# Plan of the expert blocks, down weights and the last sum of an attention and mixture-of-experts kernel rearranged

### What does this kernel compute?

```python
L_q = exterior((x_bigram @ W1_q).reshape(B, T, H, 4), (x_bigram @ W2_q).reshape(B, T, H, 4))   # 6 numbers a head
L_k = exterior((x @ W1_k).reshape(B, T, H, 4), (x @ W2_k).reshape(B, T, H, 4))
attn = softmax(causal(einsum('bqhc,bkhc->bhqk', L_q, L_k @ J6.T) * 6 ** -0.5))
x = layernorm(x + einsum('bhqk,bkhd->bqhd', attn, x @ W_v + b_v).reshape(B, T, D) @ W_o + b_o)
top2 weights of softmax(x @ w_router) over 8 experts, made to sum to 1
y = sum over the two experts of weight * ((silu(x @ w_gate[e]) * (x @ w_up[e])) @ w_down[e])
x = layernorm(x + y)            # B, T, D, H = 4, 4096, 1024, 16; hidden 1408
```

### What does the change do?

- The count and the plan of the items (about 20 small VectorE operations) are done at the end of the first block; the second block begins with the gathers of the rows, and the loads of the second weight chunk are issued after the eighth gather.
- The down weights are copied to bf16 in DRAM by 32 DMAs of GpSimd's queue, one at every 16th step of attention; the second block loads them from there by SyncE's queue.
- Side pieces of attention are moved to the steps at which a new head pair's first AV product is issued; the work on a key and query piece on VectorE is cut in two.
- In the last rows the normalisation of a row stands before the second projection of the next one.
- In the last sum ScalarE does 512 columns of a row and VectorE 512, where it was 768 and 256, and the statistics of a batch are taken during the batch before.

```diff
+WD_STEP = 72
...
+        pos = [lo + (hi - lo) * i // len(seq) for i in range(len(seq))]
+        starts = [step_no(g, p, 0) + LAG for p in range(8) if lo <= step_no(g, p, 0) + LAG < hi]
+        fixed = {}
         for i, x in enumerate(seq):
-            at_step[lo + (hi - lo) * i // len(seq)].append(x)
+            if x[0] == "kq" and starts:
+                b = min(starts, key=lambda s: abs(s - pos[i]))
+                if b not in fixed.values() and all(b > fixed[m] for m in fixed):
+                    fixed[i] = b
+        for b in starts:
+            if b not in fixed.values():
+                i = min((i for i in range(len(seq)) if i not in fixed), key=lambda m: abs(pos[m] - b))
+                if all((b > fixed[m]) == (i > m) for m in fixed):
+                    fixed[i] = b
+        for i, b in fixed.items():
+            pos = [min(s, b) if m < i else max(s, b) if m > i else b for m, s in enumerate(pos)]
+        for s, x in zip(pos, seq):
+            at_step[s].append(x)
     final = []
     for pair in range(32):
-        n = last_step(pair) + LAG + 5
+        n = last_step(pair) + LAG + 6
...
         if kind == "kq":
-            at_step["rn"][min(n + 3, SIDE_STEP["turn", i, 0])].append(i)
-            at_step["lk"][min(n + 3, SIDE_STEP["turn", i, 0])].append(i)
+            at_step["ex"][n + 1].append(i)
+            at_step["rn"][min(n + 4, SIDE_STEP["turn", i, 0])].append(i)
+            at_step["lk"][min(n + 4, SIDE_STEP["turn", i, 0])].append(i)
...
-PAIR_END = {last_step(i) + LAG + 1: i for i in range(31)}
+PAIR_END = {last_step(i) + LAG + 2: i for i in range(31)}
...
+                if n >= WD_STEP and (n - WD_STEP) % 16 == 0 and (n - WD_STEP) // 16 < NCOL * NE:
+                    q, e = divmod((n - WD_STEP) // 16, NE)
+                    g.dma_start(out=wdb_h[q][:, e, :], in_=wd_h[q][:, e, :]).then_inc(wdb_in, 16)
...
+            te.wait_ge(ranked, NSLOT)
+            te.matmul(pS[0][:, 0, 0:8], cst[:, 128:256], maccb[:], start=True, stop=True).then_inc(count, 1)
...
+            def exterior_rest(j):
...
+                for j in AFTER["ex"][n]:
+                    exterior_rest(j)
...
-                if kind == "xh":
+                if kind == "wo" and k and t > LATE:
+                    norm_rows(t - 1)
+                    split_late(t - 1)
+                if kind == "xh" and t == NSLOT - 1:
                     norm_rows(t)
                     split_late(t)
                 take_side(x)
...
+            v.wait_ge(count, 1)
+            v.tensor_copy(plan.n_t[:], pS[0][:, 0, 0:8])
...
-            def load_down(q, e):
-                if q % 2 == 0:
-                    g.dma_start(out=WB[1][:, e, :], in_=wd_h[q][:, e, 0:2048]).then_inc(wd_in[0], 16)
-                    if q:
-                        g.dma_start(out=WE[:, e, :], in_=wd_h[q][:, e, 2048:2816]).then_inc(wd_in[0], 16)
-                else:
-                    g.dma_start(out=WB[0][:, e, :], in_=wd_h[q][:, e, 0:2048]).then_inc(wd_in[1], 16)
-                    g.dma_start(out=WF[:, e, :], in_=wd_h[q][:, e, 2048:2304]).then_inc(wd_in[1], 16)
-                    g.dma_start(out=XT[:, e, 7, :], in_=wd_h[q][:, e, 2304:2816]).then_inc(wd_in[1], 16)
-
             rows = g.to_reg(NE * 2048 - 1)
+            for k in range(4):
+                g.memset(xg[k][:], 0.0)
+            g.drain()
             visits = g.to_reg(2 * NSLOT * 128 - 1)
-            load_gu(1)
-            g.wait_ge(planned, 1)
-            g.wait_ge(zeroed, 1)
             for i in range(NI):
                 if i >= 4:
                     g.wait_ge(row_t, i - 3)
...
                                      bounds_check=rows, oob_is_err=False).then_inc(row_in[i % 4], 16)
+                if i == 7:
+                    load_gu(1)
             g.wait_ge(row_t, NI)
             g.wait_ge(metad, NI)
             for c in range(2, NHC):
                 load_gu(c)
-                if c == NSPILL + 2:
-                    for k in range(NT):
-                        g.wait_ge(spill[k], 16 * (NQUAD * NSPILL // NT))
-                    for e in range(NE):
-                        g.dma_start(out=WE[:, e, :], in_=wd_h[0][:, e, 2048:2816]).then_inc(wd_in[0], 16)
-            g.wait_ge(gu, LASTC)
-            for e in range(NE):
-                load_down(0, e)
-            g.wait_ge(gu, NQUAD * NHC)
             for q in range(NCOL):
                 for i in range(NI):
                     m = q * NI + i
-                    if q < NCOL - 1 and i % 4 == 0 and i < 32:
-                        if i == 0 and q:
-                            g.wait_ge(y_mm, NI * q)
-                        load_down(q + 1, i // 4)
                     g.wait_ge(y_sb, m + 1)
                     g.indirect_dma_start(ybuf_h[q], bass.IndirectOffsetOnAxis(ap=dest[:, i:i + 1], axis=0),
                                          ys[m % NY][:], None, bounds_check=visits,
...
+            def load_down(q, e):
+                if q % 2 == 0:
+                    sy.dma_start(out=WB[1][:, e, :], in_=wdb_h[q][:, e, 0:2048]).then_inc(wd_in[0], 16)
+                    if q:
+                        sy.dma_start(out=WE[:, e, :], in_=wdb_h[q][:, e, 2048:2816]).then_inc(wd_in[0], 16)
+                else:
+                    sy.dma_start(out=WB[0][:, e, :], in_=wdb_h[q][:, e, 0:2048]).then_inc(wd_in[1], 16)
+                    sy.dma_start(out=WF[:, e, :], in_=wdb_h[q][:, e, 2048:2304]).then_inc(wd_in[1], 16)
+                    sy.dma_start(out=XT[:, e, 7, :], in_=wdb_h[q][:, e, 2304:2816]).then_inc(wd_in[1], 16)
+
...
+            sy.wait_ge(wdb_in, 16 * NCOL * NE)
+            for e in range(NE):
+                sy.dma_start(out=WE[:, e, :], in_=wdb_h[0][:, e, 2048:2816]).then_inc(wd_in[0], 16)
+            sy.wait_ge(gu, LASTC)
+            for e in range(NE):
+                load_down(0, e)
             for j in range(NQUAD):
                 w = 128 * quad_items(j)
                 sy.wait_ge(gu, LASTC + j + 1)
                 sy.dma_start(out=XT[:, j, 0:NSPILL, 0:w],
                              in_=hsp_h[:, :, j * 512:j * 512 + w].rearrange("c p n -> p c n")).then_inc(back[j], 16)
+            for q in range(1, NCOL):
+                for e in range(NE):
+                    if q > 1:
+                        sy.wait_ge(y_mm, NI * (q - 1) + 3 * e)
+                    elif e:
+                        sy.wait_ge(y_mm, 3 * e)
+                    load_down(q, e)
...
-            te.matmul(pN[:, 0:8], cst[:, 128:256], maccb[:], start=True, stop=True).then_inc(count, 1)
-            te.wait_ge(planned, 1)
...
-            for b in range(4):
+            def inverse_stds(b):
                 s.wait_ge(stat, b + 1)
                 s.activation(lnv[:, 4 * b:4 * b + 4], mv[:, 4 * b:4 * b + 4, 1], AF.Ln, bias=epsb[:, 0:1], scale=1.0)
                 s.drain()
                 s.activation(rst[:, 4 * b:4 * b + 4], lnv[:, 4 * b:4 * b + 4], AF.Exp, bias=0.0, scale=-0.5)
                 s.drain().then_inc(rstd, 1)
-                s.wait_ge(out_v, 4 * b + 4)
+
+            inverse_stds(0)
+            for b in range(4):
+                s.wait_ge(neg, b + 1)
                 for t in range(4 * b, 4 * b + 4):
-                    s.activation(og[:, t, 0:768], R[:, t, :], AF.Identity, bias=lnv[:, t:t + 1],
+                    if t == 4 * b + 2 and b < 3:
+                        inverse_stds(b + 1)
+                    s.activation(og[:, t, 0:512], R[:, t, 0:512], AF.Identity, bias=lnv[:, t:t + 1],
                                  scale=rst[:, t:t + 1]).then_inc(out_s, 1)
 
         @blk.vector
@@ -1252,48 +1335,6 @@
                 v.tensor_copy(metas[:, i, :], xg[i % 4][:, 1024:1032].bitcast(F32))
...
-            for k in range(4):
-                v.memset(xg[k][:], 0.0)
-            v.drain().then_inc(zeroed, 1)
...
-            for b in range(4):
+            def last_stats(b):
...
+            last_stats(0)
+            for b in range(4):
+                bs = slice(4 * b, 4 * b + 4)
                 v.wait_ge(rstd, b + 1)
                 v.scalar_tensor_tensor(lnv[:, bs], mv[:, bs, 0], -1.0, rst[:, bs], ALU.mult, ALU.mult)
-                v.drain()
+                v.drain().then_inc(neg, 1)
+                if b < 3:
+                    last_stats(b + 1)
                 for t in range(4 * b, 4 * b + 4):
+                    v.tensor_scalar(og[:, t, 512:768], R[:, t, 512:768], rst[:, t:t + 1], lnv[:, t:t + 1], ALU.mult, ALU.add)
                     v.tensor_scalar(og[:, t, 768:1024], tr[:, t, :], rst[:, t:t + 1], lnv[:, t:t + 1], ALU.mult, ALU.add)
-                v.drain().then_inc(out_v, 4)
+                    v.drain().then_inc(out_v, 1)
...
```

More of the change, by code:

```diff
@@ L55, in quad_items, with __init__ @@
     return min(4, NI - 4 * j)
+class Plan:
+    def __init__(self, at):
+        o = A_HR
+        self.n_t = at("n_t", [128, NE], F32, o)
+        self.cmpk = at("cmpk", [128, NE, 16], F32, o + 64)
+        self.blk_t = at("blk_t", [128, NE], F32, o + 640)
```

(117 more changed lines are left out.)

### Where does the old version spend its time?

One profiled execution on the slowest core, in us unless ns is written; L12 is line 12 of the kernel. 1 busy time (PEld: TensorE's weight loads), 2 busy tenths in 40 slices (PEclk: granted clock), 3 DMA queues, 4 the chain that ended last, 5 costly groups with the idle time before them and its releaser, 6 DMA issues. The chain is left out here.

```text
span 1863.6 us, 33009 instructions; the slowest of 8 cores (1838.0 to 1863.6 us)
## 1 busy us (share of the span) xinstructions
PE 1493.5 (80%) x10402; PEld 844.6 (45%) x10402; DVE 692.2 (37%) x1928; ACT 802.4 (43%) x1096; POOL 407.0 (22%) x461
## 2 busy tenths in 40 slices
PE   3877887878888889898986057999999998788770
PEld 2333233322233212222222046899999996566550
DVE  3466566644444433333126523332333221000164
ACT  0144665676667678888970022111111112222223
POOL 1000011210110111111200333111002105777650
PEclk8889698988999978999986557999999999999995
DMA  8411011210110142001000453589997989785567
GB/s 147 68 23 23 2 36 39 58 30 18 29 30 12 40 69 52 30 18 63 13 1 29 91 135 102 99 147 150 158 157 120 157 135 236 144 150 109 129 187 248
DMA packets 88531, 162.29 MB, mean 87 GB/s; under 512 B 13177, under 2 KB 57993, under 8 KB 87984
## 3 DMA queue, kind: packets, MB, share of 16 engines
q0 software_dynamic: 38032, 108.08, 32.8%
q1 hardware_dynamic: 50336, 52.11, 9.2%
HBM read 206.35 MB, written 40.21 MB: 132 GB/s over the span
## 5 line engine op out<-in xcount | busy, mean ns | idle before, releaser
L645 ACT ACTIVATE PT<-pS 128x1024 bf16<-128x1024 f32 (+3 forms) x640 | 540.2, 904 | 230.9 <-PE pS L571 193.7
L1120 PE MATMUL pGU<-W,XT 128*128 x4524 | 552.0, 277 | 51.6 <-issue 47.7
L1120 PEld LDWEIGHTS pGU<-W,XT 128*128 128x128 bf16 x4524 | 435.0, 99 | 142.4 <-issue 88.9
L590 PE MATMUL pAV<-PT,Vs 128*128 128x512 bf16 (+3 forms) x1280 | 382.5, 379 | 81.6 <-DVEq L723 48.7
L571 PE MATMUL pS<-QZ,KT 64*128 64x512 bf16 (+3 forms) x1280 | 246.6, 379 | 31.1 <-ACT PT L645 28.6
L1200 ACT ACTIVATE sG<-pGU 128x512 bf16<-128x512 f32 x110 | 64.5, 587 | 340.8 <-PE pGU L1120 340.8
L571 PEld LDWEIGHTS pS<-QZ,KT 64*128 64x128 bf16 x1280 | 68.0, 94 | 290.5 <-issue 286.8
L590 PEld LDWEIGHTS pAV<-PT,Vs 128*128 128x128 bf16 x1280 | 85.5, 100 | 230.1 <-issue 209.7
L1235 DVE TENSOR_TENSOR hN<-sG,pGU 128x512 bf16<-128x512 bf16 x110 | 74.1, 673 | 277.6 <-ACT sG L1200 277.4
L1063 POOL DMA_INDIRECT ybuf<-ys,dest x156 | 155.1, 994 | 80.8 <-ACT ys L1215 44.0
L1215 ACT ACTIVATE ys<-pGU,wslot 128x256 bf16<-128x256 f32 x156 | 70.1, 474 | 198.8 <-PE pGU L1120 156.6
(11 more groups left out here) (182 smaller groups left out, 1261.5 us busy)
## 6 DMA issues: line engine op xcount, KB each, us to landing
W<-w_gu POOLq DMA_DIRECT2D x88, 512.0 KB, 16.4
W<-w_dn POOLq DMA_DIRECT2D x32, 512.0 KB
xtt<-xt POOLq DMA_DIRECT2D x16, 512.0 KB, 5.2
xqt<-xq SPq DMA_DIRECT2D x16, 512.0 KB, 4.3
out_q<-og SPq DMA_DIRECT2D x16, 512.0 KB, 3.3
hsp<-hT SPq DMA_DIRECT2D x63, 128.0 KB, 9.8
XT<-hsp SPq DMA_DIRECT2D x9, 896.0 KB, 30.1
xfd<-xsc SPq DMA_DIRECT2D x16, 256.0 KB, 2.1
```

The lines of the kernel that those rows point to most:

```text
L590: te.matmul(pAV[i][:, q:512], Vf[:, c:c + 128], PT[n % NPT][:, i, q:512], start=(kc == 0), stop=(kc == 8 * g + 7)).then_inc(av, 1)
L645: s.activation(PT[n % NPT][:, :, q:512], pS[n % 2][:, :, q:512], AF.Exp, bias=0.0, scale=SCALE).then_inc(expd, 1)
L1120: return te.add_instruction(mybir.InstMatmult(name=nc.get_next_instruction_name(), start_tensor_calc=first, stop_tensor_calc=final, tile_s ...
```

### How long did it take before?

| | before |
|---|---|
| median of 3 runs | 1861.27 us |
| profiled execution, own time | 1865.17 us |
| profiled execution, span of the slowest core | 1863.6 us |
| TensorE matmul busy (share of the span) | 1493.5 us (80%) |
| TensorE weight load busy | 844.6 us (45%) |
| VectorE busy | 692.2 us (37%) |
| ScalarE busy | 802.4 us (43%) |
| GpSimd busy | 407.0 us (22%) |
| DMA packets | 162.29 MB, mean 87 GB/s |

### Faster or slower?

Run time went up by 1.1%.

The changed kernel takes 1.0112 times the time of the kernel before, 95% interval 1.0083 to 1.0142: about 21 us more, at 1880 to 1883 us. The profiled execution took 1880.07 us, its slowest core spans 1878.5 us.

What follows compares the result with a forecast made beforehand. TensorE was taken to bound the kernel nearly everywhere. Gains 20 + 8 - 5 + 15 + 5 = 43 us gave 1818 us, between 1775 and 1855; faster by over 2% 0.54, within 2% 0.36, slower 0.10.

Steps and rivals of the forecast that it cites:

- Pair changes: Attention: side pieces in front of 24 of 31 pair changes, 1.6 us each; half of 38 us counted, 20 us gained.
- a piece in front of a pair's first AV product hides the wait for VectorE: Attention: TensorE stands still 48.7 us while VectorE empties the accumulator; a side piece put there fills that wait.
- Copies, the forecast's way to a slower kernel: Attention: 32 down-weight copies, 150 us of queue, delay loads and scatters, a third exposed; about 1895 us, slower 0.10.
- Last rows: Last rows of attention: the changed order of their normalisation gives perhaps 8 us.
- Plan and gathers: Start of second block: first gather gains about 22 us, paid back in the middle of chunk 0; loss of 5 us counted.
- 22 us against 27: Gathers: about 22 us gained at the first gather; the second weight chunk takes 27 us at 154 GB/s in their queue.
- Down projections: Down projections: bf16 weights through SyncE's queue free scatters from cast loads; 24 us possible, 15 counted.
- 1.71 us an item against 1.55: Down projections: products took 1.55 us each undisturbed, 1.71 each for the 117 of the last three columns.
- Last sum: End of the kernel: splitting and overlapping the sum can give only 5 us.
- the output's DMA for the limit: Last sum: the output's 8.4 MB moves at 290 GB/s, taking 29 of the last 34 us.

Runs made afterwards that it cites:

- the four kernels: The kernel before; the kernel after, 1.0112 of its time; after with only the inversion put back, 0.9795; the kernel before with the delay alone, 1.0112.

### Why the kernel became slower, and where the prediction failed

The forecast was 1818 us, a gain of 43 us; measured was a loss of 1.1%, some 21 us. The main cause is one line of the change that the forecast did not price, and that the list of the change does not name: the inversion of a pair's sums on ScalarE (a logarithm and an exponential, 1.05 us each) was moved one step later (the line `PAIR_END`). With that line alone put back, attention (first to last score, median of the eight cores) took 889 us instead of 935 and the kernel 0.98 of the time before (interval 0.963 to 0.996). With the delay of the inversion and of the broadcast behind it alone put into the kernel before, attention rose from 918 to 944 us. That this 0.98 lies beside the forecast's 1818 us (0.977) is luck: attention alone then gains 29 us, and of the other 23 us forecast (8 - 5 + 15 + 5) little came.

- **Pair changes, 20 us counted as gained.** The step "a piece in front of a pair's first AV product hides the wait for VectorE" was right: that wait fell from 48.7 to 15.3 us on core 3. What failed is a term that the forecast put at nothing without a reason, the delay: the pair change was also when ScalarE inverted the sums, in a slot in which it had no score to work on. One step later the two operations stand between exponentials that TensorE needs. TensorE's wait for exponentials rose from 28.6 to 67.7 us, and eats the gain. The wait was moved from VectorE to ScalarE. Without the delay attention gained 28 to 30 us against before, more than the 20 counted, but mostly by another way than the forecast's: on core 5 TensorE stood still only 7 us less (121.2 us after 128.3), and the other 22 us came because the same matmuls took 767.2 us instead of 789.3, at a mean granted clock of 0.92 instead of 0.90. That the size comes near is luck.
- **More than the waits.** The delay cost 45 us of attention, on core 5 51 us (939.1 against 888.4). There the waits for emptied accumulators and for exponentials are 86 us with it and 53 without, but other waits shrank, and TensorE stood still 21 us longer in all (142.4 against 121.2). The remaining 29 us are slower matmuls: the same 4162 took 796.7 us against 767.2. The mean granted clock, made up of stretches at 1.2 and 2.4 GHz, goes with it: 0.89 with the delay and 0.92 without, and 0.90 against 0.95 from 384 to 640 us. The Trainium skill, "TensorE: Matmul & The Clock Gate", section "HAM oscillation — how this bites in real kernels", describes a kernel whose clock falls each time TensorE waits for the next slice of its data. The direction agrees with these rows, but the waits here are short, 71 of 1 us on average for the exponentials. That the added waits lowered the clock is argued from the order of the four kernels (the more standing, the lower the clock), not shown by itself.
- **Copies, the forecast's way to a slower kernel (up to 50 us exposed).** The kernel did become slower, but not in this way: the copies did not make attention long. Without them it took 934 us, with them but with the moves and the delay undone 927, with neither 925. Taking out either the copies or the moves with the delay gave 1.005 of the time before, both out 1.000, with intervals that overlap. In the changed kernel VectorE waits up to 17 us on a core for the bias that GpSimd adds behind DMA issues, without the copies up to 12; whether that is the half per cent stays open.
- **Last rows, 8 us counted.** 0.8 us came (75.2 to 74.4 us). So the place of the normalisation hardly sets the chain of those rows; what does was not looked into, and no run moved the normalisation alone.
- **Plan and gathers, a loss of 5 us counted.** The mechanism held: the loads of the second weight chunk, now behind the eighth gather, hold up the ninth. The first row came 19.2 us sooner and chunk 0 took 18.5 us more, so the two cancel; the forecast had 22 us against 27. From the chain of the kernel after, core 3 (start, length, what):

```profile
1070.93 2.25 POOL W L1096 x4
1075.59 21.88 DMA xg<-xdisp,idx
```

- **Down projections, 15 us counted.** 2.7 us of the median, inside the spread of the cores. The step that failed is the reading of 1.71 us an item against 1.55 as waiting for scatters and weights. Between the items the trace names hardly a wait for data: the gaps end in "issue", that is, TensorE waited for nothing that the profile shows. Core 3, 1545 to 1832 us, before and after:

```profile
PE pGU L1120 <- issue: 47.6, 143, 3.1
PE pGU L1120 <- ACT ys L1215: 3.9, 2, 2.2
```

```profile
PE pGU L1200 <- issue: 49.5, 145, 1.2
PE pGU L1200 <- ACT ys L1293: 1.4, 1, 1.4
```

  The DMA share between 1650 and 1700 us fell from 0.63 to 0.32 and moved little. With the weights loaded and cast by GpSimd's queue again, the copies left out and the rest as changed, the down projections took 262 us against 259. The program loads registers with addresses between the items; that the issue time is these loads is read from it, not tried.
- **Last sum, 5 us counted.** It took 2.4 us more. The forecast took the output's DMA for the limit. Before, it was a loop of ScalarE and VectorE, 6.26 us for four rows on core 1: ScalarE's rows take 3.79 us of it, and 1.86 us it waits for VectorE's part.

```profile
1823.38 3.79 ACT L1225 ACTIVATE og<-R,lnv,rst 128x768 f32<-128x768 bf16 x4 [1.87 <-DVEq L1351]
...
1829.64 3.79 ACT L1225 ACTIVATE og<-R,lnv,rst 128x768 f32<-128x768 bf16 x4 [1.86 <-DVEq L1351]
```

  After, VectorE is the limit: it does half of each row beside all statistics, 7.6 us a batch, as two batches of the chain of core 1 show:

```profile
1846.66 0.69 DVE tl L1377
...
1854.28 0.69 DVE tl L1377
...
1861.91 0.69 DVE tl L1377
```

### What carries over to other kernels?

An engine's wait at a phase change may be a free slot for another engine's work. Before moving a small operation by a step, look in the timeline at what stands beside it at the old place and at the new one, on every engine in the loop. When a filled wait does not shorten the stage, list the waits of all engines there before and after: the time may have a new name. Compare too how long the same matmuls took: a stage can lose as much to the clock as to waits. And gaps that ended by "issue" did not shrink here when the queues were relieved.

### What did the runs show that was not expected?

Two ScalarE operations of 2.2 us together, placed one step later 31 times (68 us of ScalarE's time at most), moved attention by 45 us with the pieces moved and by 26 us without. TensorE's granted clock went with it: from 384 to 640 us core 5 had 0.95 with 53 us of waits at pair changes and for exponentials over attention, 0.91 with 78 (the kernel before), 0.90 with 86 and 0.86 with 93. Over attention the same matmuls took 767 to 800 us, in that order.
